# An attention, adapter and expert-FFN layer on one core: narrower products, scores ahead of the output projection, and a reordered beginning led in by identity products

## The diff under test

`cond` uses one product for each half of the rows (two sequences of 32 rows) in place of one for all 128 rows, so each has 64 columns and `wbd` holds two blocks, not four; its two results go to one bank for each half. The mask is added by products over 32 rows in each half. The router takes fp32 rows of `xt` (padded to 32 columns) in one product for each chunk, each in a strip of 32 partitions, and the four strips are added when the logits are turned; it was twelve fp32r products. The gates are found by the rank of each expert, in fewer steps. On TensorE `scores(g + 1, 0)` stands in front of `wo_proj(g)`, and `scores(g + 1, 1)` behind it; VectorE's and ScalarE's orders follow. In the last block GpSimd instead of VectorE and ScalarE copies part of the probabilities. At the beginning 16 identity products stand in front of the first `cond`, 6 behind it, and the loads are in another order. At the end `experts_base`, `ffn_up` and `unpermute` are handed over in finer parts.

The diff, cut to its core:

```diff
             sp.dma_start(cst[:, :], consts).then_inc(d_cst, 16)
             wq_rows = wq.rearrange("(c p) k -> p c k", p=P)
+            load_x(0)
             sp.dma_start(raw["wq"][:, 0:2, :], wq_rows[:, 0:2, :]).then_inc(d_w["wq"], 16)
-            load_x(0)
+            sp.wait_ge(d_wg[0], 16)
             sp.dma_start(raw["wq"][:, 2:4, :], wq_rows[:, 2:4, :]).then_inc(d_wq2, 16)
-            for t in range(GT):
-                sp.wait_ge(d_wg[t], 16)
+            sp.wait_ge(d_wg[1], 16)
...
+                its = [A(g, COND + r) for r in range(2)]
+                if t == 0:
+                    for it in its:
+                        wait_free(pe, it)
                 for c in range(KC):
-                    last = pe.matmul(bank(it)[:, P * c:P * c + P], xs[:, g % XS, t, P * c:P * c + P],
-                                     wbd[:, t, :, :], start=True, stop=True)
-                last.then_inc(s_full(it), 1)
+                    for r, it in enumerate(its):
+                        rows = slice(P // 2 * r, P // 2 * r + P // 2)
+                        at = P * c + P // 2 * t
+                        last = pe.matmul(bank(it)[:, at:at + P // 2], xs[rows, g % XS, t, P * c:P * c + P],
+                                         wbd[rows, t, :, :], start=True, stop=True, skip_group_check=True)
+                        if t == GT - 1 and c == KC - 1:
+                            last.then_inc(s_full(it), 1)
...
+                for r, it in enumerate(its):
+                    rows = slice(P // 2 * r, P // 2 * r + T)
+                    pe.matmul(bank(it)[:, :], ident_b[rows, :, :],
+                              mask_b[rows, :].unsqueeze(1).to_broadcast([T, NH // 2, T]),
                               start=True, stop=False, skip_group_check=True)
...
-            def lora_down(g):
-
-                lr, lh = Fi(g, "LR"), Fi(g, "LH")
-                wait_free(pe, lr)
-                wait_free(pe, lh)
+            def router(g):
+
+                it = Fi(g, "LR")
+                wait_free(pe, it)
                 for i in range(2):
-                    pe.wait_ge(x1_low, 2 * g + i + 1)
-                    for it, m, w in ((lr, E, rT), (lh, P, aT)):
-                        for k in (2 * i, 2 * i + 1):
-                            last = mm3(bank(it)[0:m, 0:N], w[:, 0, k, :], w[:, 1, k, :],
-                                       x1[:, 0, k, :], x1[:, 1, k, :], k == 0, k == KC - 1)
-                        if i == 1:
-                            last.then_inc(s_full(it), 1)
+                    wait_read(pe, Fi(g, "WO", i))
+                for k in range(KC):
+                    last = pe.matmul(bank(it)[T * k:T * k + T, 0:N], rT[:, k, :], xt[:, g % 2, k, :],
+                                     start=True, stop=True, skip_group_check=True)
+                last.then_inc(s_full(it), 1)
+
+            def lora_down(g, i):
+
+                it = Fi(g, "LH")
+                if i == 0:
+                    wait_free(pe, it)
+                pe.wait_ge(x1_low, 2 * g + i + 1)
+                for k in (2 * i, 2 * i + 1):
+                    last = mm3(bank(it)[:, 0:N], aT[:, 0, k, :], aT[:, 1, k, :],
+                               x1[:, 0, k, :], x1[:, 1, k, :], k == 0, k == KC - 1)
+                if i == 1:
+                    last.then_inc(s_full(it), 1)
...
+            def idle_products(n):
+
+                for _ in range(n):
+                    pe.matmul(rings["S"][0][:, 0:P], ident, ident, start=True, stop=True)
 
             pe.wait_ge(d_cst, 16)
+            idle_products(16)
             cond(0, 0)
             cond(0, 1)
+            idle_products(6)
...
+            scores(0, 1)
             for g in range(G):
                 more = g + 1 < G
                 if g:
-                    scores(g, 0)
-                    lora_down(g - 1)
-                    experts_base(g - 1, 0)
-                    turn_logits(g - 1)
-                scores(g, 1)
-                if g:
-                    for c in range(1, KC):
-                        experts_base(g - 1, c)
+                    router(g - 1)
+                    lora_down(g - 1, 0)
+                    lora_down(g - 1, 1)
+                    if more:
+                        experts_base(g - 1, 0)
+                        turn_logits(g - 1)
+                    else:
+                        turn_logits(g - 1)
+                        experts_base(g - 1, 0)
+                    experts_base(g - 1, 1)
+                    experts_base(g - 1, 2)
+                    if not more:
+                        turn_gates(g - 1)
+                    experts_base(g - 1, 3)
                 if more:
                     qk(g + 1, "wq", Q, 0)
...
                 if g + 2 < G:
                     cond(g + 2, 0)
                     cond(g + 2, 1)
+                if more:
+                    scores(g + 1, 0)
                 wo_proj(g, 0)
                 wo_proj(g, 1)
+                if more:
+                    scores(g + 1, 1)
...
-            lora_down(G - 1)
-            experts_base(G - 1, 0)
+            low, high = (0, 1), (2, 3)
+            lora_down(G - 1, 0)
+            router(G - 1)
+            experts_base(G - 1, 0, low)
+            experts_base(G - 1, 1, low)
             turn_logits(G - 1)
-            for c in range(1, KC):
-                experts_base(G - 1, c)
+            lora_down(G - 1, 1)
+            experts_base(G - 1, 0, high)
+            experts_base(G - 1, 1, high)
             turn_gates(G - 1)
+            experts_base(G - 1, 2)
             experts_lora(G - 1, 0)
+            experts_base(G - 1, 3)
+            ffn_up(G - 1, 0)
             experts_lora(G - 1, 1)
-            ffn_up(G - 1, 0)
             ffn_up(G - 1, 1)
             ffn_down(G - 1, 0)
             ffn_down(G - 1, 1)
             ffn_down(G - 1, 2)
             ffn_down(G - 1, 3)
             pe.wait_ge(unperm_ready, KC)
-            for half in range(2):
-                for i in range(2):
-                    unpermute(half, i)
+            pe.wait_ge(y_hi, 1)
+            for i in range(2):
+                unpermute(0, 0, i, first=True)
+                unpermute(1, 0, i)
+            wait_read(pe, S_down(G - 1, 0))
+            for i in range(2):
+                unpermute(0, 1, i)
+                unpermute(1, 1, i)
+            for i in range(2):
+                pe.wait_ge(y_hi, 2)
+                unpermute(2, 0, i)
+                pe.wait_ge(y_hi, 3)
+                unpermute(3, 0, i)
+                pe.wait_ge(y_low, 1)
+                unpermute(2, 1, i)
+                pe.wait_ge(y_low, 2)
+                unpermute(3, 1, i, last=True)
...
+                gate(ve.tensor_reduce(m1, L, AX_X, ALU.max))
+                ve.tensor_tensor(odds, L, w(m1), ALU.subtract).then_inc(gap, 1)
+
+                pairs = [P, GT, E, E]
+                gate(ve.tensor_tensor(over, L.unsqueeze(2).to_broadcast(pairs), L.unsqueeze(3).to_broadcast(pairs),
+                                      ALU.subtract))
+                tie = con("tie").rearrange("p (e f) -> p e f", e=E).unsqueeze(1).to_broadcast(pairs)
+                gate(ve.tensor_tensor(over, over, tie, ALU.is_ge))
+                gate(ve.tensor_reduce(rank, over, AX_X, ALU.add))
 
             def gates_out(g):
 
-                def w(v):
-                    return v.unsqueeze(2).to_broadcast([P, GT, E])
-
                 ve.wait_ge(gexp, g + 1)
-                gate(ve.tensor_scalar(g2, e2, 1.0, None, ALU.add))
-                gate(ve.reciprocal(g1, g2))
-                gate(ve.tensor_tensor(g2, e2, g1, ALU.mult))
-                gate(ve.tensor_tensor(oh1, oh1, w(g1), ALU.mult))
-                gate(ve.tensor_tensor(oh2, oh2, w(g2), ALU.mult))
-                gate(ve.tensor_tensor(cand, oh1, oh2, ALU.add))
-                ve.tensor_scalar(gex, cand.unsqueeze(3).to_broadcast([P, GT, E, R]), SCALING, None,
-                                 ALU.mult).then_inc(gex_ready, 1)
+                gate(ve.scalar_tensor_tensor(out=top, in0=rank, scalar=1.5, in1=odds, op0=ALU.is_lt, op1=ALU.mult))
+                gate(ve.tensor_reduce(total, top, AX_X, ALU.add))
+                gate(ve.reciprocal(inverse, total))
+                for t in range(GT):
+                    last = ve.tensor_scalar(gex[:, t, :, :], top[:, t, :].unsqueeze(2).to_broadcast([P, E, R]),
+                                            inverse[:, t:t + 1], SCALING, ALU.mult, ALU.mult)
+                last.then_inc(gex_ready, 1)
...
+                if more:
+                    max_shift(g + 1, 0)
+                    max_shift(g + 1, 1)
+                if g == 0:
+                    w_los("a", raw_a, aT, 1)
                 add_x(g, 0)
+                if more:
+                    sums(g + 1, 0)
                 x1_lo(g, 0)
+                if g + 2 == G:
+                    sums(G - 1, 1)
                 add_x(g, 1)
                 if g + 2 < G:
                     cond_lo(g + 2, 0)
+                if g + 2 == G:
```

(112 more changed lines are left out.)

369 lines of the change are left out of this document (193 added, 176 removed).

## The program it belongs to

```
w = cond_weights[itok]                      # (32, 32, 32): one matrix for each sequence
c = einsum('bct,bcd->bdt', x, w)            # x: (32 sequences, 32, 512), fp32
q, k, v = c @ wq.T, c @ wk.T, c @ wv.T      # 32 heads of 16; rope on q and k
a = softmax(causal(q k^T / 4)) v
x = x + a @ wo.T
base = x @ W.T
logits = x @ Wr.T + 5 * one_hot(language)   # 8 experts
gates = softmax of the two largest logits, scattered to 8
lora = (gates * (x @ A.T)) @ B.T            # rank 16 for each expert
h = base + 2 * lora
t = h[:, perm] as (tokens, 16, 32)
t = gelu(t @ up) @ down                     # 32 -> 128 -> 32 for each of 16 heads
out = x + t[:, unperm]
```

## Where the time went without the edit

| | |
|---|---|
| median of 3 runs | 234.04 us (233.24 to 235.48) |
| the profiled execution | 235.09 us, span 233.3 us |
| mean granted TensorE clock | 0.977 |
| TensorE (PE) busy | 205.9 us, 88% |
| VectorE (DVE) busy | 155.3 us, 67% |
| GpSimd (POOL) busy | 119.5 us, 51% |
| ScalarE (ACT) busy | 114.5 us, 49% |
| chain that ended last | PE 72%, DVE 17%, issue 3%, DMA 3%, ACT 3% |
| longest idle time of PE | 10.1 us, until VectorE's first `wbd` (L1101) |

### Profiler output for the unedited kernel

How to read it: one execution, slowest core, us unless ns; L and a number is a source line. 1 busy time by engine, 2 the same in 40 slices (tenths; PEclk the granted TensorE clock), 3 DMA queues, 4 the chain that set the end, 5 groups by cost and what they waited for, 6 DMA issues and landing times.

```text
span 233.3 us, 5795 instructions
## 1 busy us (share of the span) xinstructions
PE 205.9 (88%) x2436; PEld 176.7 (76%) x2436; DVE 155.3 (67%) x329; ACT 114.5 (49%) x191; POOL 119.5 (51%) x92
## 2 busy tenths in 40 slices
PE   0279899799999999999999999997995887987994
PEld 0279858798798899877988998776884765976653
DVE  2656999996877879957178797572699941237222
ACT  3253266834614243898262438981425585232550
POOL 6638978978860015879830158898550210810000
PEclk9999999999999999999999999999999797999979
DMA  6599922300012200000362000004600000430002
GB/s 212 187 330 346 367 93 94 93 0 3 0 49 90 93 3 1 4 0 3 42 141 93 0 3 0 3 0 48 136 6 1 0 0 3 52 41 0 3 0 90
DMA packets 10857, 15.33 MB, mean 66 GB/s; under 512 B 2288, under 2 KB 6544, under 8 KB 10832
## 3 DMA queue, kind: packets, MB, share of 16 engines
q1 hardware_dynamic: 8384, 11.91, 15.1%
q0 software_dynamic: 2160, 3.05, 7.8%
q10 hardware_dynamic: 288, 0.01, 0.1%
HBM read 11.17 MB, written 3.80 MB: 64 GB/s over the span
## 4 chain that ended last, share of the span: by engine, by line
PE 72%; DVE 17%; issue 3%; DMA 3%; ACT 3%; DVEq 0%; ACTq 0%
PE ps_A L537 10%; PE ps_A L539 8%; PE ps_A L538 8%; PE ps_S L631 8%; PE ps_F L537 7%; PE ps_F L539 7%; PE ps_F L538 7%; PE ps_F L711 5%; PE ps_S L723 4%; PE ps_A L564 3%; DMA wg<-in_L_cond_weights,idx 2%; PE ps_S L611 2%; PE ps_F L739 2%; DVE small L1159 1%; DVE kbd L1147 1%
## 5 line engine op out<-in xcount | busy, mean ns | idle before, releaser
L490 POOL TENSOR_TENSOR pr<-pr,small 128x512 f32<-128x512 f32 x16 | 16.5, 1046 | 50.4 <-DVE small L1169 50.4
L864 ACT ACTIVATE pbd<-pr 32x512 f32<-32x512 f32 x52 | 32.7, 629 | 6.1 <-DVE pr L1175 5.5
L482 POOL DMA_INDIRECT out<-y,row_at x12 | 18.9, 1575 | 13.8 <-ACT y L864 10.7
L442 POOL TENSOR_TENSOR rot<-rot,cst 128x512 f32<-128x512 f32 x14 | 19.1, 1362 | 7.6 <-DVE rot L1125 7.5
L457 POOL TENSOR_TENSOR kbd<-kr,cst 128x512 f32<-128x512 f32 x16 | 21.0, 1338 | 2.1 <-PE ps_F L546 2.0
L1147 DVE TENSOR_TENSOR kbd<-kr,cst 128x512 f32<-128x512 f32 x16 | 20.0, 1278 | 2.4 <-POOL kr L446 2.3
L1078 DVE TENSOR_TENSOR xc<-ps_S,xc 128x512 fp32r<-128x512 f32 x10 | 6.8, 682 | 21.5 <-ACT xc L864 21.5
L537 PE MATMUL ps_A<-xc,wqT 128*128 128x256 f32 x64 | 18.3, 285 | 2.7 <-DVE xc L1078 2.7
L537 PE MATMUL ps_F<-xc,woT 128*128 128x256 f32 x64 | 18.2, 284 | 1.6 <-DVE xc L1078 1.6
L948 ACT ACTIVATE act<-ps_F 128x512 f32<-128x512 f32 x32 | 16.5, 603 | 5.1 <-PE ps_F L711 5.1
L564 PE MATMUL ps_A<-wbd,xs 128*128 128x128 f32 x64 | 9.9, 318 | 10.1 <-DVE wbd L1101 10.1
(11 more groups left out here) (159 smaller groups left out, 625.7 us busy)
## 6 DMA issues: line engine op xcount, KB each, us to landing
xs<-in_x SPq DMA_DIRECT2D x4, 512.0 KB, 7.4
xt<-in_xT SPq DMA_DIRECT2D x4, 512.0 KB, 3.3
out<-xt SPq DMA_DIRECT2D x3, 512.0 KB, 3.0
pbd<-in_L_attn_wq SPq DMA_DIRECT2D x2, 512.0 KB, 5.0
act<-in_L_attn_wk SPq DMA_DIRECT2D x1, 1024.0 KB, 5.5
act<-in_L_attn_wv SPq DMA_DIRECT2D x1, 1024.0 KB, 8.7
act<-in_L_attn_wo SPq DMA_DIRECT2D x1, 1024.0 KB, 9.0
out<-xt SPq DMA_DIRECT2D x2, 256.0 KB, 2.2
```

Of the source, the lines that this page charges most:

```text
L442: pool.tensor_tensor(rv, rv, con("sin").unsqueeze(1).to_broadcast([P, 2 * N // T, T]), ALU.mult).then_inc(rot_sin, 1)
L482: pool.indirect_dma_start(out=out, out_offset=bass.IndirectOffsetOnAxis(ap=row_at[:, g, c:c + 1], axis=0), in_=y[:, c, :], in_offset=None, ...
L490: pool.tensor_tensor(pr[:, i, :, :], pr[:, i, :, :], mx[:, i, :].unsqueeze(2).to_broadcast([P, NH // 2, T]), ALU.mult).then_inc(normed, 1)
L864: return sc.activation(dst, src, ACT.Copy)
```

## Forecast, written ahead of the run

The prediction took TensorE to bound the kernel (busy 205.9 of 233.3 us), until VectorE takes over in the last block. Its terms summed to 18 us, less two for new waits, giving 218 us, range 211 to 225.

## On the chip

Faster: a run takes 5.2% less time than it did.

The changed kernel took 222.26 us (median of 10 runs, 221.24 to 225.72) against 235.12 us before (10 runs): a ratio of 0.948, 95% interval 0.9433 to 0.9527, so about 12 to 13 us less. The forecast was 218 us, range 211 to 225.

A forecast was written before the change was run, and what follows sets the result against it.

The forecast's parts named there:

- six terms: Whole kernel: savings of 3.6 (router), 2 (mask), 1.5 (conditioning), 3 (beginning), 5 (last block) and 3 us (end), sum 18 us.
- new waits: Whole kernel: two us taken off the 18 us saving for waits that appear anew, none of them named.
- the beginning: Start of the kernel: identity products give 1.8 us back, row gather lands about a us earlier; 3 us less.
- the last block: Last block, chain through VectorE: scores a projection earlier and gates in half the steps return most idle time; 5 us less.
- The conditioning: Conditioning products: half the columns in two row halves, up to 1 us a block unless weight loads hold them; 1.5 us counted.
- The router: Router in each block: four single fp32 products in column strips replace twelve; 0.9 us a block, 3.6 us in all.
- the mask: Mask products in each block: a quarter of the rows each, run in pairs; 0.5 us a block, 2 us in all.
- The end: End of the kernel: the same shorter gates and finer handing over; 3 us less.
- The other side: Scores before the projection wait for GpSimd's key blocks, each block losing 4 to 5 us: 236 us; chance of slower 0.03.

## Looking back

### Why the prediction was right, and where its terms were not

The forecast said 16 us less (18 us from six terms, less 2 for new waits); 12.9 us less was measured, within the range. The direction and the reason, that time taken from TensorE counts in full and that VectorE holds the last block, were right. Several sizes were not, and they offset each other: in the two profiles the beginning came out 4.7 us worse than forecast and the last block 5.5 us better. That the sum came so near is in part luck.

**The main cause.** The change pays in the last block, whose stage fell from 39.99 to 29.51 us in the profiles. There the softmax of the last block, its maxima, sums and transposes on VectorE, has no work of a next block to hide behind. With half of its scores in front of the output projection, VectorE does their maxima, sums and one transpose while TensorE multiplies. The same scores also fill 1.6 us in which TensorE had waited for the operand of that projection. TensorE's idle time in that stage fell from 7.1 to 1.1 us. Putting the old order of the scores back, with all the rest of the change kept, gave back 6.7 us of the 11.0 us that separate the two kernels at equal clock (227.0 against 220.3 us, both at a clock of 0.992); the last block took 37.09 us again, of which TensorE was idle for 4.9. That is the part at equal clock: eight of the eleven executions with the old order ran at a lower clock, and by the medians it costs 10.3 us (232.56 against 222.28). Putting only the old gate steps back cost 2.3 us (224.1 against 221.7 us at a clock of 0.985, in means of three). Whether the two shares add up wasn't tried. What the move of some probability copies to GpSimd gives was not tried.

**The last block, forecast 5 us, measured 10.5.** The mechanism was right and the size half of it. The forecast named the lower clock of that stage (0.88 over 28 us) but priced only its idle time, 5.5 us. The two go together: that stage ran at 0.91 before, at 1.00 or 0.95 with the new order, and at 0.91 with the old order put back. The busy time fell by 4.5 us, of which shorter router and mask products explain 0.8 + 0.35 = 1.2 us; most of the other 3.3 us is clock. In the kernel before it fell right behind the long wait for VectorE: it read 0.57 from 180.9 to 184.2 us, and 64 products took 3.27 us there that take 1.88 in the changed kernel. With the old order back, the same products as in the changed kernel kept TensorE busy for 32.21 us, not 28.39. The forecast also counted 11 gate steps before the change; there were 20, and 11 after, so that they were about halved is right.

**The beginning, forecast 3 us less, measured 1.7 us more up to the conditioning of block 1** (39.71 against 37.97 us; 1.1 to 3.5 more over five profiles with this opening). This is the step that failed. The forecast, 1.8 us from identity products in front of the first conditioning and about 1 us from an earlier row gather, added what the first products save to the earlier landing of the row gather, as if the opening were a chain of these two. They did come earlier: the q projection started at 13.52 us, not 15.28. But behind it the opening is set in good part by GpSimd's queue. GpSimd waits for wk to land, issues four gathers, and only then does the rope and the key blocks for which the first scores wait. GpSimd in the changed kernel (start us, length us):

```profile
16.17 0.98 POOL L458 DMA_INDIRECT xt<-in_w2b,permc  x1 [6.88 <-DMA act<-in_L_attn_wk]
...
21.19 1.28 POOL L467 TENSOR_TENSOR rot<-rot,cst 128x512 f32<-128x512 f32 x1
...
31.46 2.81 POOL L482 TENSOR_TENSOR kbd<-kr,cst 128x512 f32<-128x512 f32 x2
```

and in the kernel before:

```profile
15.24 0.97 POOL L433 DMA_INDIRECT xt<-in_w2b,permc  x1 [5.42 <-DMA act<-in_L_attn_wk]
...
20.21 1.31 POOL L442 TENSOR_TENSOR rot<-rot,cst 128x512 f32<-128x512 f32 x1
...
30.65 2.82 POOL L457 TENSOR_TENSOR kbd<-kr,cst 128x512 f32<-128x512 f32 x2
```

All of it is 0.8 to 1.0 us later here, since wk took 7.6 us to land, not 5.5, though it was issued about 1.2 us earlier (that half of wq now shares its time in the queues is argued from the order of the loads; no run isolates it); TensorE then waits 1.7 us for the key blocks, where it had waited 0.4. This is shown by a run: with the four gathers issued without the wait for wk, the rope began at 19.66 us and the conditioning of block 1 at 38.34, 1.4 us earlier than here and 0.7 earlier than in any of five profiles with the wait. (No gain of the whole kernel could be told from the noise: median 222.68 us.)

A later wk is not the whole of it, though. Over those five profiles GpSimd issued its first gather at 14.76 to 16.37 us (15.24 before) and began the key blocks at 30.04 to 31.63 us (30.65 before), so sometimes earlier than in the kernel before, and yet the conditioning of block 1 never started before 39.05 us. In three of the five the clock also fell somewhere between 28 and 41 us, to 0.72 or 0.76. What the opening lost is thus explained in part only.

What is there in every profile is a new wait, in front of the conditioning of block 1 itself. The changed kernel's first conditioning product waits for both of its PSUM banks, since each tile now writes to both, and the second comes free only when ScalarE has copied v out of it; before, the first tile needed one bank. The changed kernel and the one before:

```profile
39.71 2.00 PE L618 MATMUL ps_A<-wbd,xs 64*128 64x64 f32 x32 [0.78 <-ACT vz L970]
```

```profile
37.97 2.07 PE L564 MATMUL ps_A<-wbd,xs 128*128 128x128 f32 x16
```

The 0.78 us stood in all seven profiles of the changed kernel and of its variants, with early gathers or without identity products too. The forecast had taken off 2 us for waits that appear anew without naming any; this is one, and no run removed it. The identity products are worth about 1 us, not 1.8: without them the spans were 1.0 and 1.3 us longer at equal clock, in few executions.

**The conditioning, forecast 1.5 us, measured next to nothing.** It takes 2.00 us in the timeline, where it took 2.05 to 2.07. The forecast had made a condition that the weight loads don't hold it, and counted the gain all the same. The load for 64 rows and 128 columns takes 188 ns (median), the one for 128 rows took 192 ns, and there are twice as many. The Trainium skill, "TensorE: Matmul & The Clock Gate", section "LDWEIGHTS (loading the stationary operand)", says that the columns, not the rows, set the time of a load, and these two numbers agree. That the loads are what holds this group is the likely reading; no run took them away.

**The router, forecast 0.9 us a block, measured 0.8** (0.57 us for twelve products 0.12 us apart, 1.4 us), and **the mask, forecast 0.5, measured 0.35** (two pairs of 0.32 us for 0.45 and 0.54). The stages of blocks 1 and 2 got 0.9 and 0.8 us shorter, and no new wait appeared in them.

**The end, forecast 3 us, measured 3.0,** but half of it is clock: the same code took 32.10 us at a clock of 1.00 and 33.4 to 33.6 us at 0.95, against 35.08 us at 0.94 before. The forecast had built on shorter gates and finer handing over. With the old gate steps put back the end took 33.90 us against 33.56, both at 0.95, so the gates' share was 0.3 us; the finer handing over wasn't tried by itself.

**The other side.** The forecast named one way to a slower kernel: that the scores in front of the projection wait for GpSimd's key blocks, which had ended 2 us before that place. In the changed kernel they waited for nothing in blocks 1 to 3.

### What to carry to other kernels

In a software pipeline look at the last stage by itself: what is hidden elsewhere by the next block's work stands open there, and moving the start of its longest chain on another engine in front of a long product was worth more here (6.7 us at equal clock) than the shorter router and mask products (1.2 us a block). Between two groups that reuse the same two banks leave work for TensorE: side by side they cost 4.1 us a block here. At the start, follow the queue that issues and computes in order, here GpSimd's, before counting what an earlier first product gives. And when a group of products is spread over more banks, look at when the last of these banks comes free: here that was a new wait of 0.8 us.

### What the runs showed of the hardware that was not expected

The granted clock of one kernel differs from execution to execution: 0.962 to 1.000 for the changed kernel, with spans from 224.0 down to 219.4 us, the same instructions in the same order. In the last block and the end, identical code took 29.5 + 32.1 us at a clock of 1.00 and 31.2 + 33.6 us at 0.95, so 3.2 us between two profiles can be clock alone; the spans of timed executions had to be matched by clock before 1 to 2 us could be told apart.

Standing idle from the start cost TensorE nearly half its speed, and the clock column didn't show it: the first conditioning took 3.68 us without identity products in front of it and 2.00 us with them (3.75 us in the kernel before, and 2.07 in its next block), while the granted clock from 8 to 14 us read 1.00 in all three.

Idle time within the program did show in it: behind 2.4 us of waiting in the last block the clock of the kernel before fell to 0.57 (180.9 to 184.2 us), and behind a wait of 2.8 us with the old order of the scores put back to 0.63 (181.1 to 185.7 us). Not every fall had idle time right in front: with the early gathers it read 0.71 from 43 to 51 us, while TensorE was busy for all 8.00 us.
